# New queue orders of the four compute engines in a two-block transformer with six local-attention layers

**Profile.** The page is one execution under the profiler, slowest core; times in us unless marked ns, Lnnn a source line. Parts: engine busy times, 40 slices in busy tenths (PEclk is TensorE's granted clock), DMA queues, the critical chain, the costliest instruction groups (busy, mean ns, idle before and its releaser), DMA issues.

```text
span 419.9 us, 18277 instructions; the slowest of 8 cores (409.3 to 419.9 us)
## 1 busy us (share of the span) xinstructions
PE 375.8 (89%) x7609; PEld 311.4 (74%) x7609; DVE 287.3 (68%) x825; ACT 297.6 (71%) x906; POOL 212.0 (50%) x243
## 2 busy tenths in 40 slices
PE   6899897999989999999999999999998896699795
PEld 5677576788868888878778888888887784565473
DVE  3488626386766787778777676767676556999475
ACT  2478625589886989888888888888888473456251
POOL 1147516675765666666667575857473000556100
PEclk8899998799998999999999999999999999699998
DMA  7994032000061003300250016000000000000000
GB/s 158 317 320 145 0 121 83 3 5 3 5 201 55 5 3 118 140 3 4 74 183 5 3 23 233 4 3 5 4 3 3 2 2 1 2 0 2 0 2 12
DMA packets 10477, 23.69 MB, mean 56 GB/s; under 512 B 1086, under 2 KB 8476, under 8 KB 9628
## 3 DMA queue, kind: packets, MB, share of 16 engines
q1 hardware_dynamic: 10396, 22.54, 17.0%
HBM read 22.40 MB, written 0.13 MB: 54 GB/s over the span
## 4 chain that ended last, share of the span: by engine, by line
PE 69%; DVE 16%; issue 5%; ACT 5%; POOL 2%; DMA 1%; SPq 1%; DVEq 0%; ACTq 0%; POOLq 0%
PE PS L482 12%; PE PS L519 7%; PE PS L504 6%; PE PS L560 6%; PE PS L534 5%; PE PS L573 5%; PE PS L517 4%; PE PS L1033 4%; PE PS L529 3%; PE PS L598 2%; DVE bm L1215 2%; PE PS L611 2%; DVE rq L805 2%; PE PS L1060 2%; DVE SH L1228 2%
## 5 line engine op out<-in xcount | busy, mean ns | idle before, releaser
L703 ACT ACTIVATE SH<-PS,nb,rq 128x64 f32<-128x64 f32 x192 | 75.4, 400 | 11.2 <-DVE nb L820 10.9
L959 POOL TENSOR_TENSOR qk<-t,rt 128x512 f32<-128x512 f32 x48 | 61.9, 1291 | 18.0 <-DVE t L794 13.3
L967 POOL TENSOR_TENSOR SH<-SH,rs 128x256 f32<-128x256 f32 x48 | 29.4, 613 | 70.9 <-DVE rs L829 47.4
L950 POOL TENSOR_TENSOR rt<-rt,LT 128x512 f32<-128x512 f32 x48 | 61.6, 1283 | 6.9 <-DVE rt L784 5.3
L482 PE MATMUL PS<-XS,WL 128*128 128x128 f32 x384 | 56.0, 292 | 1.7 <-DVE XS L332 0.6
L482 PEld LDWEIGHTS PS<-XS,WL 128*128 128x128 f32 x384 | 50.7, 202 | 4.5 <-issue 1.8
L560 PEld LDWEIGHTS PS<-lpt,lv 32*64 32x64 f32 x1728 | 31.1, 134 | 14.8 <-issue 13.0
L560 PE MATMUL PS<-lpt,lv 32*64 32x64 f32 (+1 forms) x1728 | 36.1, 221 | 5.5 <-issue 2.5
L669 ACT ACTIVATE sq<-PS 128x512 f32<-128x512 f32 x48 | 28.3, 589 | 17.5 <-DVE rt L784 17.5
L703 ACT ACTIVATION_READ_ACCUMULATOR SH<-PS,nb,rq 128x1 f32 x192 | 38.0, 198 | 0.0
L784 DVE STREAM_SHUFFLE rt<-PS 128x512 f32<-128x512 f32 x48 | 35.6, 741 | 0.4
(11 more groups left out here) (198 smaller groups left out, 844.5 us busy)
## 6 DMA issues: line engine op xcount, KB each, us to landing
WL<-in_wl SPq DMA_DIRECT2D x6, 2048.0 KB, 10.4
WB<-in_w SPq DMA_DIRECT2D x8, 512.0 KB, 7.5
W<-in_f SPq DMA_DIRECT2D x6, 341.0 KB
WM<-in_wmod SPq DMA_DIRECT2D x2, 384.0 KB, 6.8
W<-in_f SPq DMA_DIRECT2D x6, 128.0 KB
TAB<-in_tabs SPq DMA_DIRECT2D x1, 512.0 KB, 9.5
WG<-in_wgu SPq DMA_DIRECT2D x2, 128.0 KB, 6.8
W<-in_f SPq DMA_DIRECT2D x6, 42.5 KB
```

The lines of the kernel that those rows point to most:

```text
L703: x = e.activation(pe_[:, p, u * DH:(u + 1) * DH], PS[:, B_ITEM[n % 2], u * DH:(u + 1) * DH], ACT.Exp, bias=nb[:, p, u:u + 1], scale=rq[:, ...
L950: e.tensor_tensor(x, x, table, ALU.mult).then_inc(s_t2, 1)
L959: e.tensor_tensor(qk[:, p, :], t1[:, p, :], rt[:, p, :], ALU.add).then_inc(s_add, 1)
```

**Starting point.**

| | us |
|---|---|
| time, three executions | 417.78, 419.78, 431.5 (median 419.78) |
| span of the profiled execution, slowest core | 419.9 |
| spans of the 8 cores | 409.3 to 419.9 |
| PE busy | 375.8 (89%) |
| ACT busy | 297.6 (71%) |
| DVE busy | 287.3 (68%) |
| POOL busy | 212.0 (50%) |

**Computes.**

```python
# twice: adaptive layer norm, attention of 16 heads, gated residual; then a feed-forward part
x = x + ga * attention_0(layernorm(x) * (1 + ca) + sa)      # "block 0", masked where a score is 0
x = x + gb * local_stack(layernorm(x) * (1 + cb) + sb)
x = x + ga * attention_1(layernorm(x) * (1 + ca) + sa)      # "block 1", flash style, 4 key blocks of 64
x = x + gb * fp4_ffn(layernorm(x) * (1 + cb) + sb)

def local_stack(x):                 # 6 layers
    for i in range(6):
        q, k, v = split(shift_tokens(x) @ Wqkv[i])          # 16 heads of 64
        q, k = l2norm(q) * qs, l2norm(k) * ks, then rotary tables (xpos)
        x = softmax(band(q @ k.T * 8)) @ v @ Wo[i] + x      # windows of 32, each sees the one before
        a, g = split(layernorm(shift_tokens(x)) * gain + bias) @ W1[i] + b1
        x = (a * gelu(g)) @ W2[i] + b2 + shifted x
    return x

# block 1: running maximum m and sum l over 4 key blocks; o is divided by l after each of them
o = (exp(m_old - m) * o + exp(s - m) @ v) / l
```

**Patch.** It permutes the queues of PE, ACT, DVE and POOL in the local stack and in both blocks. No operation is added or taken away. In the local stack PE takes the output projection of an item two places back ahead of the values of the next, and the norms of the fourth item ahead of an output projection; ACT takes the fourth item's squares behind an evacuation of values and of attention output. `(down, 1, -1)` at the end of a round and `(down, 1, -2)` at the head of the next name the same place, and so do ACT's `norms` and DVE's `weights_behind`. The stages behind the last round (`early`, `evac_early`, `quantize`) get other places too. In the blocks PE's `values` waits in addition for the evacuation of the pair's projected values. The PE and ACT orders of block 0, ACT's of block 1, DVE's of block 0 and POOL's of both are permuted in the same manner and are left out here.

```diff
@@ -650,12 +650,14 @@
             rounds([
-                (values, 4, -3), (project, 4, 0), (scores, 4, -1), (half_centre, 1, 0), (project, 4, 1), (project_v, 4, 0),
-                (half_variance, 1, 0), (early, 8, -1), (norms, 4, 0), (project, 4, 2), (norms, 4, 1), (values, 4, -2),
-                (early, 8, 0), (scores, 4, 0), (project_out, 4, -3), (values, 4, -1), (scores, 4, 1), (early, 8, 1),
-                (project_out, 4, -2), (project_out, 4, -1), (norms, 4, 2), (early, 8, 2), (centre, 1, -1), (project, 4, 3),
-                (variance, 1, -1), (early, 8, 3), (project_v, 4, 2), (scores, 4, 2), (values, 4, 0), (early, 8, 4), (early, 8, 5),
-                (gate, 1, -1), (hidden, 1, -1), (early, 8, 6), (project_out, 4, 0), (norms, 4, 3), (down, 1, -1)],
+                (down, 1, -2), (values, 4, -3), (project, 4, 0), (scores, 4, -1), (project, 4, 1),
+                (project_v, 4, 0), (norms, 4, 0), (project, 4, 2), (half_centre, 1, 0), (norms, 4, 1),
+                (values, 4, -2), (scores, 4, 0), (half_variance, 1, 0), (project_out, 4, -3),
+                (project_out, 4, -2), (values, 4, -1), (scores, 4, 1), (early, 8, 0), (project_out, 4, -1),
+                (early, 8, 1), (norms, 4, 2), (centre, 1, -1), (project, 4, 3), (early, 8, 2),
+                (variance, 1, -1), (project_v, 4, 2), (early, 8, 3), (early, 8, 4), (scores, 4, 2),
+                (early, 8, 5), (values, 4, 0), (gate, 1, -1), (hidden, 1, -1), (early, 8, 6), (norms, 4, 3),
+                (early, 8, 7), (project_out, 4, 0)],
@@ -764,14 +766,14 @@
             rounds([
-                (norms, 4, -1), (exps_high, 4, -2), (evac_early, 8, -2), (evac, 4, -3), (squares, 4, 0),
-                (exps_low, 4, -1), (exps_high, 4, -1), (half_square, 1, 0), (squares, 4, 1), (evac_early, 8, -1), (evac_v, 4, 0),
-                (half_deviation, 1, 0), (norms, 4, 0), (evac_early, 8, 0), (norms, 4, 1), (squares, 4, 2), (evac, 4, -2),
-                (exps_low, 4, 0), (evac, 4, -1), (evac_early, 8, 1), (exps_high, 4, 0), (exps_low, 4, 1),
-                (exps_high, 4, 1), (evac_early, 8, 2),
-                (spread, 1, -1), (norms, 4, 2), (evac_early, 8, 3), (deviation, 1, -1),
-                (squares, 4, 3), (evac_v, 4, 2), (gate_table, 1, -1), (evac, 4, 0), (evac_early, 8, 4), (gates, 1, -1),
-                (exps_low, 4, 2), (evac_early, 8, 5)],
+                (exps_low, 4, -2), (exps_high, 4, -2), (evac, 4, -3), (squares, 4, 0), (exps_low, 4, -1),
+                (exps_high, 4, -1), (half_square, 1, 0), (squares, 4, 1), (norms, 4, 0), (evac_v, 4, 0),
+                (norms, 4, 1), (evac, 4, -2), (squares, 4, 2), (half_deviation, 1, 0), (exps_low, 4, 0),
+                (evac_early, 8, -2), (evac_early, 8, -1), (evac, 4, -1), (exps_high, 4, 0),
+                (exps_low, 4, 1), (exps_high, 4, 1), (evac_early, 8, 0), (evac_early, 8, 1),
+                (spread, 1, -1), (norms, 4, 2), (evac_early, 8, 2), (deviation, 1, -1), (evac_early, 8, 3),
+                (evac_v, 4, 2), (gate_table, 1, -1), (evac, 4, 0), (evac_early, 8, 4), (squares, 4, 3),
+                (evac_early, 8, 5), (gates, 1, -1), (norms, 4, 3)],
@@ -916,12 +918,14 @@
             rounds([
-                (sums, 4, -2), (quantize, 7, -1), (partners, 4, 0), (join, 2, 0), (maxima, 4, -1), (rotary, 4, 0), (quantize, 7, 0),
-                (partners, 4, 1), (sums, 4, -1), (turn, 4, -2), (rotary, 4, 1), (half_apply, 1, 0), (partners, 4, 2), (keys, 4, 0),
-                (turn, 4, -1), (maxima, 4, 0), (keys, 4, 1), (rotary, 4, 2), (maxima, 4, 1), (quantize, 7, 1), (quantize, 7, 2),
-                (sums, 4, 0), (middle, 1, -1), (turn, 4, 0), (quantize, 7, 3), (partners, 4, 3), (quantize, 7, 4), (keys, 4, 2),
-                (normed, 1, -1), (sums, 4, 1), (rotary, 4, 3), (quantize, 7, 5), (turn, 4, 1), (maxima, 4, 2), (weights_before, 1, -1),
-                (gated, 1, -1), (weights_between, 1, -1), (finish, 1, -1), (weights_behind, 1, -1), (join, 2, 1), (keys, 4, 3)],
+                (partners, 4, 0), (quantize, 7, 0), (sums, 4, -2), (maxima, 4, -1), (rotary, 4, 0),
+                (partners, 4, 1), (weights_behind, 1, -2), (join, 2, 0), (turn, 4, -2), (quantize, 7, 1),
+                (sums, 4, -1), (rotary, 4, 1), (keys, 4, 0), (turn, 4, -1), (partners, 4, 2),
+                (maxima, 4, 0), (keys, 4, 1), (half_apply, 1, 0), (rotary, 4, 2), (maxima, 4, 1),
+                (quantize, 7, 2), (middle, 1, -1), (sums, 4, 0), (partners, 4, 3), (keys, 4, 2),
+                (turn, 4, 0), (weights_before, 1, -1), (quantize, 7, 3), (quantize, 7, 4), (normed, 1, -1),
+                (quantize, 7, 5), (weights_between, 1, -1), (sums, 4, 1), (maxima, 4, 2), (rotary, 4, 3),
+                (gated, 1, -1), (quantize, 7, 6), (turn, 4, 1), (finish, 1, -1), (join, 2, 1), (keys, 4, 3)],
@@ -969,9 +973,9 @@
             rounds([
-                (rotated, 4, 0), (add, 4, 0), (divide, 4, -1), (rotated, 4, 1), (add, 4, 1), (rotated, 4, 2), (add, 4, 2),
-                (divide, 4, 0), (table, 2, 4), (divide, 4, 1), (table, 2, 5), (rotated, 4, 3),
-                (add, 4, 3), (divide, 4, 2)])
+                (rotated, 4, 0), (add, 4, 0), (divide, 4, -1), (rotated, 4, 1), (add, 4, 1), (table, 2, 4),
+                (rotated, 4, 2), (table, 2, 5), (add, 4, 2), (divide, 4, 0), (divide, 4, 1),
+                (rotated, 4, 3), (add, 4, 3), (divide, 4, 2)])
@@ -1052,6 +1056,7 @@
                 p = t % 2
+                e.wait_ge(g_vev, FIRST + n + 1)
@@ -1074,24 +1079,26 @@
                 in_order(k * NS, [
-                    (project_v, 0), (project, 0), (scores, 0), (project_v, 1), (project, 1), (scores, 1),
-                    (project_v, 2), (project, 2), (scores, 2), (project_v, 3), (project, 3), (scores, 3),
-                    (project_v, 4), (project, 4), (turn, 0), (scores, 4), (project_v, 5), (project, 5), (values, 0),
-                    (turn, 1), (scores, 5), (project_v, 6), (project, 6), (values, 1), (turn, 2), (scores, 6),
-                    (project_v, 7), (project, 7), (project_out, 0), (values, 2), (turn, 3), (scores, 7),
-                    (project_out, 1), (values, 3), (turn, 4), (project_out, 2), (values, 4), (turn, 5),
-                    (project_out, 3), (values, 5), (turn, 6), (project_out, 4), (values, 6), (turn, 7),
-                    (project_out, 5), (values, 7), (project_out, 6), (project_out, 7)])
+                    (project, 0), (project_v, 0), (scores, 0), (project, 1), (project_v, 1), (project, 2),
+                    (scores, 1), (project_v, 2), (scores, 2), (project_v, 3), (project, 3), (project_v, 4),
+                    (project, 4), (scores, 3), (turn, 0), (project_v, 5), (scores, 4), (values, 0),
+                    (project, 5), (project_out, 0), (turn, 1), (project_v, 6), (scores, 5), (project, 6),
+                    (values, 1), (turn, 2), (project_v, 7), (project, 7), (scores, 6), (turn, 3),
+                    (values, 2), (scores, 7), (project_out, 1), (values, 3), (turn, 4), (project_out, 2),
+                    (turn, 5), (values, 4), (project_out, 3), (turn, 6), (values, 5), (project_out, 4),
+                    (values, 6), (turn, 7), (project_out, 5), (values, 7), (project_out, 6),
+                    (project_out, 7)])
...
...
@@ -1281,23 +1289,25 @@
                 in_order(k * NS, [
-                    (maxima, 0), (running, 0), (subtract_first, 0), (subtract_second, 0), (maxima, 1), (running, 1),
-                    (subtract_first, 1), (subtract_second, 1), (sums, 0), (totals, 0), (weights, 0), (maxima, 2),
-                    (running, 2), (subtract_first, 2), (subtract_second, 2), (sums, 1), (totals, 1), (weights, 1),
-                    (maxima, 3), (running, 3), (subtract_first, 3), (subtract_second, 3), (sums, 2), (totals, 2),
-                    (weights, 2), (maxima, 4), (running, 4), (subtract_first, 4), (subtract_second, 4), (sums, 3),
-                    (totals, 3), (weights, 3), (maxima, 5), (running, 5), (subtract_first, 5), (subtract_second, 5),
-                    (sums, 4), (totals, 4), (weights, 4), (maxima, 6), (running, 6), (subtract_first, 6),
-                    (subtract_second, 6), (sums, 5), (totals, 5), (weights, 5), (maxima, 7), (running, 7),
-                    (subtract_first, 7), (subtract_second, 7), (sums, 6), (totals, 6), (weights, 6), (sums, 7),
-                    (totals, 7), (weights, 7), (divide, 6), (divide, 7), (evac_pt, 6), (evac_pt, 7)])
+                    (maxima, 0), (running, 0), (subtract_first, 0), (subtract_second, 0), (maxima, 1),
+                    (running, 1), (subtract_first, 1), (sums, 0), (subtract_second, 1), (maxima, 2),
+                    (totals, 0), (running, 2), (weights, 0), (subtract_first, 2), (subtract_second, 2),
+                    (sums, 1), (maxima, 3), (totals, 1), (running, 3), (weights, 1), (subtract_first, 3),
```

(66 more changed lines are left out.)

**Estimate beforehand.** The prediction took PE to bound the local stack, the largest stage, and DVE to bound block 1. It summed 419.8 - 2.5 - 0.5 - 0.3 = 416.5 us, between 411 and 422, with chance 0.68 for within 2%.

**After the run.** Faster: a run takes 1.1% less time than it did.

| | before | after |
|---|---|---|
| time, median of four executions each | 420.98 us | 415.31 us |
| range | 417.78 to 431.5 | 414.38 to 418.34 |
| span of the profiled execution, slowest core | 419.9 us | 412.3 us |
| spans of its 8 cores | 409.3 to 419.9 | 406.5 to 412.3 |

The ratio is 0.9892 (95% interval 0.9852 to 0.9933): the changed kernel is faster by 1.1%, which is about 4.5 us. The medians of the table differ by more, because the first one counts an execution of 431.5 us that fell in the slower state that some executions of any kernel show and that the ratio leaves out.

What follows compares the result with a forecast made beforehand.

Steps and rivals of the forecast that it cites:

- Bound of the stack: Local stack: PE is busy for 216.32 of 228 us, so any order of the queues can win at most 11.7 us.
- Wait for the keys: Local stack: score matmuls wait 7.7 us in 21 waits for normalised keys; a third, about 2.5 us, would be won.
- Issue time at the values matmuls: Local stack: 11.2 us of weight loads at the values line are issue time of small matmuls, which no order removes.
- Block 1: Block 1, bound by DVE (7.73 us busy of 8): interleaving hides only short gaps; with the tail, 0.5 us won.
- the division of pair 6: Tail of block 1: DVE divides pair 6 before summing pair 7; 1.17 us leave pair 6's chain, a 1.23 us sum moves back.
- Block 0: Block 0: worth another 0.3 us at most, since PE is nearly full there as well.
- The strongest way to the other side: Stack: late squares of the fourth item cost 0.8 us in 12 rounds, ending at 429 us; slower by over 2%: 0.10.
- The clock: Whole kernel, smaller risk: shifted gaps may add or remove one 8 us stretch of low clock, about 3 us either way.

**Why the prediction was right in time and wrong in place.**

**The main cause.** The time fell by 1.1% because the last items of the stack no longer wait behind operations that nobody needs yet. Two engines held them. On PE the first-half layer norm and the first early projection of block 1 stood ahead of the matmuls that apply the attention weights to the values (with the projection's evacuation ahead of theirs on ACT). On VectorE a reciprocal that waited 0.90 us for its input (1.47 us once PE's part was gone) stood ahead of a transpose that these matmuls read. The last round of the stack, from the 11th to the 12th `finish` (the operation of VectorE that ends a half layer), went from 19.8 to 16.7 us on every core, with PE busy for 16.6 us in both, and moving the eighth early projection ahead of the last `down` (the matmuls that end the stack) took the handover to block 1 from 6.9 to 6.0 us. With only the stages that run behind the last round at their new places these stretches took 18.9 and 5.9 us (time ratio to the kernel before 0.9950), with all other new orders and without these places 19.8 and 6.9 us (1.0016), and with these places and the one swap of transpose and reciprocal 17.3 and 5.9 us (0.9885).

The two parts do not add up: the swap wins nothing while the layer norm stands in the way and 1.6 us behind the new places. The values matmuls of the third of the last four items started 5.4 us behind the 11th `finish` before. With the new orders but the old places of the stages that run behind the last round the transpose was done at 4.2 us and they still started at 5.4, behind the layer norm; with the new places alone they started at 5.4, because the transpose ended at 5.3; with both they started at 3.8 us, and in the changed kernel at 3.6.

**Bound of the stack: right.** The prediction said that PE is busy for 216.32 of 228 us and that an order can win little there. It is busy for 217.88 of 228 us now, and the first to the eleventh `finish` took 214.8 and 215.5 us. But the stretch that was read, 96 to 324 us, ends where the last round begins (322.1 to 342.6 us on that core), and there PE was busy for only 16.6 of 20.5 us. That is where the change found its gain.

**Wait for the keys: wrong, and this is the step that failed.** It gave 2.5 us to "a third of the 7.7 us" that score matmuls wait for normalised keys. That wait is 7.1 us after (over the eight cores 7.3 to 8.4 us before and 7.0 to 7.8 after), and the ten steady rounds did not get shorter. The forecast read the change by its repeated part, which runs twelve times, and put the stages behind the last round at nothing without a reason, though the diff moved nearly all of them. Their new places and the swap alone won 3.4 of the 4.0 us: PE had waited 0.8 and 0.6 us there behind a stage that nobody needed yet.

**Issue time at the values matmuls: read wrongly.** The prediction took 11.2 us of such waits for the nature of small matmuls, which no order takes away. They are 7.2 us after; in their place the weight loads of the norms matmuls (L517) show 5.2 us of "issue" in place of 2.1, and the rounds are as long as before. So an order does move this time, though it won none by it. "Issue" says only that the profile shows no releaser: the 0.63 us so named ahead of the last item's values matmuls ended with an evacuation on ACT, and are gone after.

**Block 1: the size and the sign are not shown.** 0.5 us was counted. With the blocks' orders alone block 1 took 45.4 us in the median in place of 45.9, in the changed kernel 46.6; the cores of one execution differ by more (44.9 to 47.8). At the tail the division of pair 6 did leave the chain of waits, but another delay came in, told of below.

**Block 0: wrong sign.** 0.3 us less was forecast, 0.6 us more was measured (42.2 to 42.8), with the blocks' orders alone as well; why was not looked into. The first round of the stack behind it gave back 1.0 us.

**The strongest way to the other side did not come.** Squares that hold up each round by 0.8 us would have made the ten rounds 8 us longer; they became 0.7 us longer, less than they differ between the cores of one execution (213.9 to 218.0 us before). The clock, named as the smaller risk of about 3 us either way, moved the first round by about 1 us in favour of the change.

So 416.5 us against 415.31 us was a sum whose terms were 2.5, 0.5 and 0.3 us in the wrong places, with a true term of 4.0 us missing. The number was near by luck; the account behind it was not right.

The Trainium skill ("Trainium Architecture — The Big Picture", section "Inside one NeuronCore") says that each engine has an instruction stream of its own and that they meet only through semaphores. The traces agree: with only the new places of the stages behind the last round, PE's values matmuls are held by VectorE's transpose alone, and they start 0.05 us behind its end (5.38 and 5.33 us behind the 11th `finish`). They show as well that nothing passes in a queue: the transpose ran 1.6 us earlier once it stood ahead of the reciprocal that waited 1.47 us.

**What to carry to other kernels.**

Where a software pipeline interleaves the next phase's first stages with the last items of this one, look at that one round by itself: cut the span at events that both kernels have and compare stretch by stretch and core by core. A stage that the next phase needs, placed one slot too early, costs the whole wait of its input. Check also that the stretch whose busy time bounds the gain covers every place that the change touches. And a gain may need a change on two engines at once: here two holds of the same matmuls ended within 0.1 us of each other, so removing either alone showed nothing. Do and undo each part alone and together before calling a swap useless.

**What the runs showed of the hardware.**

A tiny scan of VectorE can last as long as a large operation of GpSimd. `running` reads two SBUF tiles of 128x16 and takes 0.19 us; the 16 scans of block 1 sum to 3.07 us on six cores of the kernel before. On cores 4 and 7 two of them took ten times as long. VectorE, then GpSimd, of the kernel before on core 4:

```profile
363.19 1.87 DVE L1224 TENSOR_TENSOR_SCAN mx<-LIM,bm 128x16 f32<-128x16 f32 x1
...
369.40 1.86 DVE L1224 TENSOR_TENSOR_SCAN mx<-LIM,bm 128x16 f32<-128x16 f32 x1
```

```profile
363.11 1.90 POOL L1334 TENSOR_TENSOR SH<-SH,wt 128x1024 f32<-128x1024 f32 x1
...
369.32 1.90 POOL L1334 TENSOR_TENSOR SH<-SH,wt 128x1024 f32<-128x1024 f32 x1
```

Each began 0.08 us behind GpSimd's division and ended 0.04 to 0.05 us behind it. The Trainium skill ("SBUF — State Buffer", section "SBUF: two separate sides") says that the two engines share a port pair, and that a VectorE operation with two SBUF inputs and a GpSimd operation that reads SBUF lock each other out of it for a whole instruction; the trace agrees. The new order of block 1 runs into this on all eight cores: one scan of 1.5 and one of 1.0 us, 5.3 us for the 16 in place of 3.07. So 2.2 us of VectorE's time in block 1 was given away, which may be why its interleaving shows no gain; it was not tried apart.

The clock behind block 0 sets the length of the first round of the stack. At 72 to 80 us the granted clock was 0.79 on two of eight cores before and 0.57 to 0.70 on the others; after, 0.79 on five and 0.57 on three. On cores at 0.79 that round took 38.7 to 38.9 us, on those at 0.57 in the same stretch 39.7 to 40.8. In the traces of two further kernels with the new orders of the stack and of block 0, three cores stayed at 1.00 there, and it took them 37.2 to 37.5 us. With only the blocks' orders changed six cores had 0.79. So the new order of block 0 ends 0.6 us later and on most cores meets a shorter stretch at the lower clock. Why it does was not tried.

The clock also went with the long form of block 1 before. Block 1 took 49.7 us on the two cores (4 and 7) where the granted clock was 0.64 and then 0.72 for 8 us each, and 45.9 us on six, of which five showed 1.00 throughout and one 0.79 in one such step. Core 4, with the 8 us ahead of the fall:

```profile
349.00:357.00 8.00, 4.79 (x36) 3.55 (x33) 6.66 (x11) 3.38 (x8) 0.41 (x2) 1.00 0.00 1
357.00:365.00 8.00, 5.68 (x26) 4.43 (x24) 7.73 (x13) 2.30 (x7) 5.64 (x11) 0.64 0.01 3
365.00:373.00 8.00, 6.65 (x39) 4.75 (x38) 7.77 (x12) 4.52 (x11) 3.16 (x8) 0.72 0.00 0
```

PE had been busy for 4.79 of 8 us when the clock fell from 2.4 to 1.2 GHz for part of these steps. Eight score matmuls took 2.08 us there and 1.13 us on core 1, whose clock stayed up. PE is not the engine that bounds block 1. The slower scores may have come late enough to move VectorE's scans under GpSimd's divisions: only on these two cores did the scans take 6.4 us in place of 3.07. That is an argument from the order of events, and no run tried it apart.
